# Pairwise bilinear products: ten pairs a quarter with the batch on the partitions, six as eight nodes by 16 features

## What was changed

Pairs 4 to 19 now all meet quads 0 and 1 in another form than the fold: ten of them as batch tiles (six before), and six (5, 8, 11, 14, 16, 18) as "fold4" tiles, in which eight nodes stand with 16 features each in four slots, and GpSimd adds the four products in sequence. A fourth 0/1 matrix, `pick8`, sums them. In a quarter this makes 58 fold tiles (78 before), 6 fold4, 40 batch (24) and 15 own, again in 195 slots. Eleven own tiles a quarter are spilled (nine before), and ScalarE does up to four reductions a slot (three). Buffers change by one or two each.

```diff
-MOVING = 13
-MULT = 10
+MOVING = 14
+MULT = 8
 LOW = 12
-HIGH = 4
+HIGH = 5
-XN = 6
+XN = 5
-REDUCE = 3
+REDUCE = 4
-BATCH_PAIRS = list(range(8, N // 2, 2))
+FOLD4_PAIRS = [5, 8, 11, 14, 16, 18]
+BATCH_PAIRS = [a for a in range(4, N // 2) if a not in FOLD4_PAIRS]
+MULT_QUADS = [0] + list(range(2, NQ - 1))
...
-    fold = [("fold", 2 * q + a, m) for q in range(1, NQ) for m in range(q) for a in range(2)
-            if m > 1 or 2 * q + a not in BATCH_PAIRS]
+    fold = [("fold", 2 * q + a, m) for q in range(1, NQ) for m in range(q) for a in range(2) if m > 1 or q == 1]
+    fold4 = [("fold4", a, 0) for a in FOLD4_PAIRS]
     batch = [("batch", a, b) for a in BATCH_PAIRS for b in range(NB)]
     own = [("own", d, k) for d in range(NQ // 2) for k in range(3)]
...
+    slots = 2 * len(fold) + 4 * len(fold4) + len(batch) + len(own)
+    due = [(4 + slots * (i + 0.5) / len(fold4), tile) for i, tile in enumerate(fold4)]
+    due += [(6 + (slots - 16) * i / len(batch), tile) for i, tile in enumerate(batch)]
+    due += [(10 + (slots - 20) * i / len(own[:-2]), tile) for i, tile in enumerate(own[:-2])]
+    due.sort(key=lambda d: d[0])
+    out, at = [], 0
+    while fold or due:
+        if due and (not fold or at >= due[0][0]):
+            out.append(due.pop(0)[1])
+        else:
+            out.append(fold.pop(0))
+        at += {"fold": 2, "fold4": 4}.get(out[-1][0], 1)
+    return out + end
...
-SPILLED = [j for j, (_, (kind, d, k)) in enumerate(ALL) if kind == "own" and (k == 0 or k == 1 and d < 4)]
+SPILLED = [j for j, (_, (kind, d, k)) in enumerate(ALL) if kind == "own" and (k == 0 or k == 1 and d < 4 or k == 2 and d < 2)]
...
+                elif kind == "fold4":
+                    dve.wait_ge(oct_ready, 16 * (ch + 1))
+                    wait_low_free(j)
+                    product(v, low_of(j), twice(oct8[:, 0, :]))
+                    for k in range(1, 4):
+                        f = ADDS[j] + k - 1
+                        dve.wait_ge(fold_ready, f - HIGH + 1)
+                        product(v + k, high[:, f % HIGH, :, :], twice(oct8[:, k, :]))
...
-                elif kind == "fold":
-                    pool.wait_ge(prod_ready, BY_DVE[LAST_SLOT[j] + 1])
-                    pool.tensor_tensor(low_of(j), low_of(j), high[:, FOLDS[j] % HIGH, :, :],
-                                       ALU.add).then_inc(fold_ready, 1)
+                elif kind in ("fold", "fold4"):
+                    for k in range(NSLOT[j] - 1):
+                        f = ADDS[j] + k
+                        pool.wait_ge(prod_ready, BY_DVE[FIRST_SLOT[j] + k + 2])
+                        if k:
+                            pool.wait_ge(fold_ready, f)
+                        pool.tensor_tensor(low_of(j), low_of(j), high[:, f % HIGH, :, :], ALU.add).then_inc(fold_ready, 1)
...
-            for what, k in ORDER + [("end", FIRST_SLOT[-1] + BEHIND)] * (16 * BPROD):
+            for p, (what, k) in enumerate(ORDER):
                 if what == "sums":
+                    if p == SLOT_AT[-1] + 1:
+                        while edge < 16 * len(BATCH_TILES):
+                            reduce_edge(edge // 16, edge % 16)
+                            edge += 1
+                        while done < CHUNKS * len(BATCH_PAIRS):
+                            store_batch(done)
+                            done += 1
                     out_sums(k)
```

More of the change, by code:

```diff
@@ L45 @@
 SPILL = 2
-REDUCE = 3
+REDUCE = 4
 BEHIND = 5
-BATCH_PAIRS = list(range(8, N // 2, 2))
+FOLD4_PAIRS = [5, 8, 11, 14, 16, 18]
+BATCH_PAIRS = [a for a in range(4, N // 2) if a not in FOLD4_PAIRS]
+MULT_QUADS = [0] + list(range(2, NQ - 1))
+NM = len(MULT_QUADS)
 NB = CH // P
 def chunk_tiles():
-    fold = [("fold", 2 * q + a, m) for q in range(1, NQ) for m in range(q) for a in range(2)
-            if m > 1 or 2 * q + a not in BATCH_PAIRS]
+    fold = [("fold", 2 * q + a, m) for q in range(1, NQ) for m in range(q) for a in range(2) if m > 1 or q == 1]
+    fold4 = [("fold4", a, 0) for a in FOLD4_PAIRS]
     batch = [("batch", a, b) for a in BATCH_PAIRS for b in range(NB)]
     own = [("own", d, k) for d in range(NQ // 2) for k in range(3)]
[L59 to L67, removed]
+    end = own[-2:]
+    slots = 2 * len(fold) + 4 * len(fold4) + len(batch) + len(own)
[11 more added lines that the diff above has]
+    return out + end
 CHUNK = chunk_tiles()
@@ L73 @@
 KIND = [t[0] for _, t in ALL]
-NSLOT = [2 if kind == "fold" else 1 for kind in KIND]
+NSLOT = [{"fold": 2, "fold4": 4}.get(kind, 1) for kind in KIND]
 FIRST_SLOT = [sum(NSLOT[:j]) for j in range(len(ALL) + 1)]
@@ L77 @@
 VS = FIRST_SLOT[NT]
-FOLDS = [KIND[:j].count("fold") for j in range(len(ALL) + 1)]
+ADDS = [sum(NSLOT[i] - 1 for i in range(j)) for j in range(len(ALL) + 1)]
 BATCHES = [KIND[:j].count("batch") for j in range(len(ALL) + 1)]
 BATCH_TILES = [j for j in range(len(ALL)) if KIND[j] == "batch"]
-SPILLED = [j for j, (_, (kind, d, k)) in enumerate(ALL) if kind == "own" and (k == 0 or k == 1 and d < 4)]
+SPILLED = [j for j, (_, (kind, d, k)) in enumerate(ALL) if kind == "own" and (k == 0 or k == 1 and d < 4 or k == 2 and d < 2)]
 SPILLED_SLOTS = [FIRST_SLOT[j] for j in SPILLED]
@@ L139, in edges_of @@
     kind, a, b = tile
-    if kind == "batch":
+    if kind in ("batch", "fold4"):
         return [(r, 2 * a + u) for r in range(8)]
@@ L149, in tile_no, with build @@
     return ch * NT + CHUNK.index(tile)
-def build(nc, xv, xm, xn, xd, w, wb, out, out_b):
+def build(nc, xv, xm, xo8, xn, xd, w, wb, out, out_b):
     with ExitStack() as ctx:
@@ L161, in build @@
         mult = sb("mult", [P, MULT, 2, CH])
+        oct8 = sb("oct8", [P, 4, CH])
         x_nat = sb("x_nat", [P, XN, CH])
@@ L172, in build @@
         zeros = sb("zeros", [P, P])
+        pick8 = sb("pick8", [P, 64])
         pick4 = sb("pick4", [P, 64])
@@ L180, in build @@
         const_ready = sem("const_ready")
+        pick8_ready = sem("pick8_ready")
         w_first = sem("w_first")
@@ L184, in build @@
         mult_ready = [sem(f"mult_ready{i}") for i in range(MULT)]
+        oct_ready = sem("oct_ready")
         x_nat_ready = [sem(f"x_nat_ready{i}") for i in range(XN)]
@@ L203, in mult_no @@
         def mult_no(ch, q):
-            return ch * (NQ - 1) + q
+            return ch * NM + MULT_QUADS.index(q)
         def own_no(ch, d, k):
@@ L276, in wait_summands @@
                         pe.wait_ge(spill_prod_ready, SPILLS[j] + 1)
-                pe.wait_ge(fold_ready, FOLDS[tiles[-1] + 1])
+                pe.wait_ge(fold_ready, ADDS[tiles[-1] + 1])
             def sums(g):
@@ L281, in sums @@
                 wait_position_free(SUMS_AT[g])
+                if g == 0:
+                    pe.wait_ge(pick8_ready, 2)
                 if g < NGROUPS - 1:
@@ L287, in sums @@
                     s = i // 2
-                    pick = pick4 if KIND[j] == "fold" else pick2
+                    pick = {"fold4": pick8, "fold": pick4, "own": pick2}[KIND[j]]
                     for u in range(2):
                         q = 2 * (i % 2) + u
-                        mm = pe.matmul(ps_sums(g)[32 * q:32 * q + 32, :], pick[:, 32 - 4 * s:64 - 4 * s], low_of(j)[:, u, :],
+                        mm = pe.matmul(ps_sums(g)[32 * q:32 * q + 32, :], pick[:, 32 - 8 * s:64 - 8 * s], low_of(j)[:, u, :],
                                        start=s == 0, stop=s == TILES // 2 - 1)
@@ L327, in _ @@
             dve.memset(pick2[:, :], 0.0).then_inc(const_zero, 1)
-            dve.wait_ge(const_zero, 2)
+            dve.memset(pick8[:, :], 0.0).then_inc(const_zero, 1)
+            dve.wait_ge(const_zero, 3)
+            dve.memset(pick8[:, 32:40], 1.0).then_inc(const_zero, 1)
             for r in range(4):
@@ L352, in _ @@
                 elif kind == "fold":
-                    n, f = mult_no(ch, b), FOLDS[j]
+                    n, f = mult_no(ch, b), ADDS[j]
                     if j == 0:
@@ L373, in _ @@
         def _(pool):
+            pool.wait_ge(const_zero, 4)
+            cols = pick8[:, 32:40]
+            pool.affine_select(out=cols, in_=cols, compare_op=ALU.is_ge, fill=0.0, base=0,
+                               pattern=[[-16, 8]], channel_multiplier=1).then_inc(pick8_ready, 1)
+            pool.wait_ge(pick8_ready, 1)
+            pool.affine_select(out=cols, in_=cols, compare_op=ALU.is_ge, fill=0.0, base=15,
+                               pattern=[[16, 8]], channel_multiplier=-1).then_inc(pick8_ready, 1)
             def wait_low_free(j):
@@ L456, in load_mult @@
                 if n >= MULT:
-                    pch, old = divmod(n - MULT, NQ - 1)
-                    end = tile_no(pch, ("fold", 2 * NQ - 1, old))
+                    pch, i = divmod(n - MULT, NM)
+                    old = MULT_QUADS[i]
+                    end = tile_no(pch, ("fold", 2 * NQ - 1 if old else 3, old))
                     sp.wait_ge(prod_ready, BY_DVE[LAST_SLOT[end] + 1])
@@ L463, in load_mult, with load_oct @@
```

(20 more changed lines are left out.)

## The program it belongs to

```python
# inputs (2048, 40, 64), param (64, 780, 64), float32; the 780 edges are all (i, j) with i < j < 40
p = inputs[:, rowidx]
q = inputs[:, colidx]
out = jnp.einsum('bie,fie,bif->bi', p, param, q)
return out[:, None, :]          # (2048, 1, 780)
```

## Baseline

| | before |
|---|---|
| median of 3 runs | 891.15 us (891.01 to 891.94) |
| profiled execution | 891.75 us, span 889.9 us |
| TensorE busy | 880.6 us, granted clock 0.999 |
| VectorE busy | 846.8 us |
| GpSimd busy | 812.5 us |
| ScalarE busy | 472.0 us |
| moved by DMA | 153.84 MB, 173 GB/s on average |

### Its profile

The page is one execution under the profiler, slowest core; times in us unless marked ns, Lnnn a source line. Parts: engine busy times, 40 slices in busy tenths (PEclk is TensorE's granted clock), DMA queues, the critical chain, the costliest instruction groups (busy, mean ns, idle before and its releaser), DMA issues.

```text
span 889.9 us, 15317 instructions
## 1 busy us (share of the span) xinstructions
PE 880.6 (99%) x4616; PEld 330.4 (37%) x4616; DVE 846.8 (95%) x753; ACT 472.0 (53%) x3202; POOL 812.5 (91%) x352
## 2 busy tenths in 40 slices
PE   9999999999999999999999999999999999999996
PEld 4333333333333333333333334333333333333332
DVE  7999999999999999999999999999999999999995
ACT  1256665665225665656613557565551365755664
POOL 5999999898899998989899999898989998999985
PEclk9999999999999999999999999999999999999999
DMA  9843544355864344526585535443666544443411
GB/s 353 320 160 135 188 143 141 112 197 175 304 212 161 127 170 140 168 93 203 191 304 191 166 129 175 145 140 127 207 221 249 192 154 155 164 142 130 133 61 37
DMA packets 68482, 153.84 MB, mean 173 GB/s; under 512 B 10672, under 2 KB 10928, under 8 KB 68400
## 3 DMA queue, kind: packets, MB, share of 16 engines
q1 hardware_dynamic: 51264, 127.16, 42.4%
q10 hardware_dynamic: 17136, 25.70, 8.0%
HBM read 127.66 MB, written 25.17 MB: 172 GB/s over the span
## 4 chain that ended last, share of the span: by engine, by line
PE 97%; ACT 1%; POOL 1%; issue 0%; DVE 0%; POOLq 0%; ACTq 0%; DVEq 0%
PE ps L257 68%; PE ps L291 19%; PE ps L268 10%; ACT bprod L416 1%; POOL low L388 1%; PE ps L301 0%; POOLq L153 0%; DVE high L343 0%; ACT o_blk L403 0%; ACTq L405 0%; DVE bprod L343 0%; DVE low L343 0%; DVE zeros L325 0%; DVEq L342 0%
## 5 line engine op out<-in xcount | busy, mean ns | idle before, releaser
L388 POOL TENSOR_TENSOR low<-low,high 128x1024 f32<-128x1024 f32 x312 | 730.4, 2373 | 68.2 <-DVE high L343 67.6
L257 PE MATMUL ps<-moving,wT 64*128 64x512 f32 x2736 | 633.3, 599 | 0.8
L343 DVE TENSOR_TENSOR low<-ps,mult 128x1024 f32<-128x1024 f32 x312 | 378.1, 1212 | 17.3 <-PE ps L257 16.3
L416 ACT ACTIVATE bprod<-bprod 128x64 f32<-128x64 f32 x1536 | 368.8, 242 | 45.8 <-ACT o_blk L403 30.8
L257 PEld LDWEIGHTS ps<-moving,wT 64*128 64x128 f32 x2736 | 253.8, 186 | 367.3 <-issue 232.1
L343 DVE TENSOR_TENSOR high<-ps,mult 128x1024 f32<-128x1024 f32 x312 | 378.0, 1212 | 10.6 <-PE ps L257 10.5
L416 ACT ACTIVATION_READ_ACCUMULATOR bprod<-bprod 128x1 f32 x1536 | 287.8, 187 | 0.1
L403 ACT ACTIVATE o_blk<-ps 128x512 f32<-128x512 f32 x93 | 55.5, 597 | 319.2 <-PE ps L291 319.2
L291 PE MATMUL ps<-low,pick 128*32 128x512 f32 x1488 | 179.7, 598 | 0.5 <-POOL low L388 0.5
L343 DVE TENSOR_TENSOR bprod<-ps,x_nat 128x1024 f32<-128x1024 f32 x96 | 116.4, 1212 | 4.9 <-PE ps L268 4.9
L268 PE MATMUL ps<-wB,moving 64*128 64x512 f32 x384 | 100.7, 601 | 0.0
(11 more groups left out here) (6 smaller groups left out, 0.6 us busy)
## 6 DMA issues: line engine op xcount, KB each, us to landing
wT<-w SPq DMA_DIRECT2D x139, 320.0 KB, 3.0
xo<-xd SPq DMA_DIRECT2D x60, 512.0 KB, 4.4
out<-o_blk ACTq DMA_DIRECT2D x93, 256.0 KB, 2.1
moving<-xv SPq DMA_DIRECT2D x79, 256.0 KB, 4.7
mult<-xm SPq DMA_DIRECT2D x35, 512.0 KB, 5.5
wB<-wb SPq DMA_DIRECT2D x24, 256.0 KB, 3.3
x_nat<-xn SPq DMA_DIRECT2D x16, 256.0 KB, 6.6
out_b<-b_out ACTq DMA_DIRECT2D x24, 32.0 KB, 2.1
```

What stands on the lines that cost most here:

```text
L257: mm = pe.matmul(ps_slot(v)[:, u, :], wT[rows, g % WSLOTS, n % GROUP * P:n % GROUP * P + P], moving_of(ch, pairs[u])[rows, :], start=True, ...
L343: dve.tensor_tensor(to, ps_slot(v), by, ALU.mult).then_inc(prod_ready, 1)
L388: pool.tensor_tensor(low_of(j), low_of(j), high[:, FOLDS[j] % HIGH, :, :], ALU.add).then_inc(fold_ready, 1)
L416: act.activation(products, products, ACT.Copy, accum_out=b_out[:, n % 2, b, e:e + 1]).then_inc(reduced, 1)
```

## Expected

TensorE was taken to set the pace, with VectorE a close second limit. Sums save 25 to 27 us and moved slots give back about 3, leaving about 867 us; couplings add one or two: 868 us, range 860 to 880.

## Measured

Faster: a run takes 1.3% less time than it did.

The changed kernel takes 879.4 us (878.7 to 879.55) against 891.08 us: a ratio of 0.9865, 95% interval 0.9848 to 0.9882, or 11.7 us less. That is inside the stated range of 860 to 880, but half of the 23 us of the likeliest case. The profiled execution has a span of 877.7 us. From the start of the first slot to that of the last it became 11.9 us shorter (872.1 to 860.2 us); what follows the start of the last slot takes 13.0 and 12.7 us, so the gain lies between the two ends.

The account below looks back on a forecast made before the run.

Parts of the forecast that it names:

- the stated range of 860 to 880: Whole kernel: the predicted range in us around 868 us; faster was given a chance of 0.84.
- the likeliest case: Whole kernel: the predicted time of 868 us, 23 us less than before.
- The 14 groups of sums save 25 to 27 us on the path: TensorE's sums: 14 of 93 groups go, at 1.82 to 1.92 us each, all taken off the path.
- VectorE is a second limit with a floor of about 853 us: VectorE: about 838 us busy plus 15.5 us idle in the first and last 20 us, close behind TensorE.
- The coupling costs one or two us beyond the sum: Four-deep ring and other engines: VectorE holds TensorE now and then, one or two us over about 867 us.
- Eight own products less on VectorE: VectorE's own products: eight of 744 move to ScalarE, so busy time falls from 846.8 to about 838 us.
- ScalarE and GpSimd come late with reductions and four-slot tiles (the way to a slower kernel, 897 us): Ring stops TensorE over a microsecond at 24 four-slot tiles and most of 79 sums: about 897 us; slower had chance 0.11.
- 64 slots that move to the batch form cost 3 us: TensorE's slots: 64 move from L257 to L268, at 0.93 instead of 0.88 us, giving about 3 us back.

## Afterwards

### Why the prediction was right about the direction and wrong about the size

The main cause of the 11.7 us is the shorter time that TensorE spends on sums, and about half of that saving was swallowed by VectorE. Sums shortened in the kernel before by 0.25 us in each of 93 groups (23 us together), with nothing else changed, made it 11.9 us faster: 879.18 against 891.1 us. VectorE's relief has a share in it too: with the eight products given back to VectorE the changed kernel takes 883.17 us, so 3.8 of the 11.7 us are there only with them gone.

- **The 14 groups of sums save 25 to 27 us on the path.** This step failed. Each group's duration was right (1.85 to 1.92 us in the timeline), but the whole of it was counted as path, because TensorE was busy 99% and held 97% of the chain. In the kernel before, 32 of 92 stretches between two groups of sums did not move when the sums became shorter. VectorE had no gap in 31 of them: one of 9.03 us, for example, was eight of its products at 1.13 us. The other stretches gave 12.6 us.
- **VectorE is a second limit with a floor of about 853 us.** The sum was right, but the way it was used was not. A floor for the whole kernel lets TensorE and VectorE lend each other time across it. With a ring of four positions neither can run far ahead, and the stretches between two groups of sums (8.4 slots on average) show the result: each takes about as long as the slower of the two needs there, and the kernel's time is the sum of these larger values. Each engine's own sum is smaller. After the first 16 us VectorE waited 38 times in the kernel before, for 26.6 us in all, and not in every stretch.
- **The coupling costs one or two us beyond the sum.** The sum without it was 867 us, and it came to about 12 us. The mechanism had been named (VectorE "close enough to hold TensorE now and then"), and its size was missed by a factor of six or more. That 879.4 us still lies inside the range, by 0.6 us, is luck: no term of the sum leads there.
- **Eight own products less on VectorE.** Their 9 us of busy time did go (846.8 to 837.5 us). In the changed kernel they are worth 3.8 us: with nine spilled tiles instead of eleven it takes 883.17 us. In the kernel before they are worth nothing (891.18 against 891.25 us): most of what VectorE gained there it waited (26.6 us of waits became 34.3).
- **ScalarE and GpSimd come late with reductions and four-slot tiles (the way to a slower kernel, 897 us).** They did not decide it. The 897 us do not follow from their own terms either: over a microsecond at each of 24 tiles and at most of 79 groups is more than 60 us on top of 867, not 30. With half of the reductions left out the changed kernel took 877.47 us, 1.9 us less; with eight fewer products on GpSimd it became slower. The kernel before with shortened sums and eight products fewer on VectorE, but with none of the new tiles, took 877.35 us, so the four-slot tiles, the further batch tiles and their reductions cost about 2 us together. As an estimate it is 2 to 5 us, since the shortened sums take 23 us off TensorE and the 14 groups 26 us. That ScalarE's reductions are most of this is likely from the two numbers, but was not separated from the rest.
- **64 slots that move to the batch form cost 3 us.** This term had no ground. The 0.93 and 0.88 us behind it come from shares rounded to whole per cents. In the kernel before, the step from a slot's start to what TensorE starts next is 0.904 us on average for the 96 batch slots and for the 684 others, and 0.86 us most often for both. Without the term the sum is about 865 us, and the coupling about 14 us.

The page counts TensorE as busy while the ring holds it: its share stayed at 99% when 23 us of its work were taken away. The Trainium skill's "Perfetto Trace Analysis", section "Identifying the Most-Contended Engine", says that the busy share of matmuls is a poor measure of how close TensorE is to its limit. The traces agree: it reads 99% at spans of 889.9 us and 877.7 us, and 98% at the 861.8 us of the changed kernel with batch products over half of the elements. The Trainium skill's "Perfetto Trace Analysis", section "Optimization Strategy", speaks of kernels in which the most-contended engine changes over time. The traces agree with this too: it changed from one group of sums to the next, with 36 of 92 stretches that took the whole saving of TensorE and 32 that took none.

### What to carry to other kernels

Where two engines are both busy for 95% of the time or more and are tied by a short ring, count a saving stretch by stretch: take the distance between two marks of the order (here the groups of sums) and see whether it is the one engine's steps or the other's that fill it. The sign to read is whether the second engine has a gap in the stretch: VectorE had none in 31 of the 32 stretches that shorter sums did not shorten. The step between slots says less. A step of 1.13 us means that TensorE is held there, while the page calls it busy. But a step of 0.86 us does not mean that TensorE sets the length: in one of these stretches, of 9.03 us, six of the eight slots took 0.86 us. Relieve both engines together: in the kernel before, eight products less on VectorE alone were worth 0 us, sums shortened by 0.25 us a group alone 11.9 us, and both 13.9 us.

### What was not expected of the hardware

ScalarE's reductions took 10% of the chain in the changed kernel (stretches of up to 11.6 us), but with half of them left out the time fell by only 0.2% (1.9 us), although ScalarE's share of the chain fell from 11% to 1%: where several engines are near their limit, a chain that runs through one of them says little of what its relief is worth. And with the batch products halved, which relieved VectorE of about 75 us of busy time, the changed kernel gained 16 us; beside TensorE (73%) the chain then ran through ScalarE's reductions (19%), not through GpSimd (1%), which had the higher busy share (94% against 82%).
